# Attention part of a transformer block on one core: a batch change re-timed, keys sent once, table products in half arrays

## The chip, the cores and the metric

The kernel runs on one core of one Trainium2 chip. A core has five engines that run their own instruction streams and meet at semaphores: TensorE (PE in the profile, its weight loads as PEld), VectorE (DVE), ScalarE (ACT), GpSimd (POOL) and SyncE (SP), which here only issues transfers. The metric is the device time of one execution in microseconds (us), lower is better. The kernel before took 2520.7 us, the median of three runs (2520.62 to 2525.5).

## The reference

The input is 4 images of 32 x 32 positions with 384 channels. The first half of the block is attention with 12 heads of 32 channels, and a bias on the scores that is made of the query and two tables, one for the distance in rows and one for the distance in columns. The second half is a mixture of experts on the result, which the change does not touch. Cut to what matters:

```python
x = x + conv_ref(ln_c(x), ...)
    # conv_ref: hw = 1024 tokens of each image, 12 heads of 32
    q, k, v = heads(x @ Wq + bq), heads(x @ Wk + bk), heads(x @ Wv + bv)
    attn = einsum('bqd,bkd->bqk', q, k) / sqrt(32)
    attn = attn + einsum('bhwc,hkc->bhwk', rq, Rh)[..., None] \
                + einsum('bhwc,wkc->bhwk', rq, Rw)[..., None, :]
    out = softmax(attn) @ v
    return out @ Wp + bp
t = x + ffn_ref(ln_t(x), ...)     # shared expert + 2 of 3 routed experts
```

`ln_c` subtracts the mean over the 384 channels of a token and divides by the root of the variance plus 1e-6.

## The kernel before, in words

`attention` handles one image (a "batch") after the other; `experts` follows and is the same in both kernels. In a batch the 12 heads go in 3 groups of 4, and each group in 2 halves of 512 queries. That makes 4 x 3 x 2 = 24 units. A unit has 32 slots: 8 key tiles of 128 keys times 4 heads. In a slot TensorE makes the scores of one key tile and one head as two products (L885 with the high parts of the split numbers, L886 with the low parts and the bias rows); ScalarE takes the exponential into a tile `PT` (L654). Two slots of lag later TensorE multiplies four heads' `PT` with V (L898, 128 x 32 weights, so that four heads stand abreast in the array).

Beside its slots each unit carries work for the units behind it, in fixed slots:

- the row maxima of the next unit: TensorE makes the scores once more with keys and queries swapped (L867), DVE reduces them (L757), folds the two halves (`nm_min`, L761), TensorE turns the result (L871, item "nm"), and DVE and a transfer put it into the queries' extra row (`nmT`, L746, L515). The slots that follow read that row;
- the q product of the unit after next, from it the table products "G" (L786 with `rel_g`: 4 tiles of 128 queries, each three products of 128x512), which ScalarE takes out of the bank (L633) into `g_flat`; SP writes `g_flat` to memory and reads it back skewed (L500, L511), TensorE turns it ("bt", L850) into rows of Q;
- in the first half of a group the k product of the next group, in the second half its v product; k and q go to memory and come back with heads in other partitions (L442 to L457, L469 to L487);
- the softmax divisor of the unit before ("den", L907): GpSimd adds the `PT` of key tiles 0 to 6 in `psum_acc` (L586, 24 additions in a unit), and ones times `psum_acc` plus ones times the last key tile gives the sums; then DVE's reciprocal, ScalarE's and DVE's split of the result, and the output product ("proj");
- at a batch change, spread over the units 6b+3, 6b+4 and 6b+5: the next image is loaded (L407) in two loads of four 128-token tiles into the same home `xt`, statistics are taken by DVE and GpSimd (L682, L686, L537, L539), DVE normalises (L693), and TensorE turns the eight tiles ("T", L808) into `xT`, which the k, q and v products read.

All these products but the scores share two "misc" banks. A bank is free again when DVE has done the item's "lo" step (for "T" `xT_lo`, L719).

`timetable()` writes the order by hand: `put(item, pe=n, act=n, ve=n, gp=n, sp=n)` files an item under a slot number on each engine, and within a slot a fixed rule sorts. Each engine then runs its list in order and waits on semaphores. SP is one queue in order too: a transfer whose source isn't ready holds all behind it. The tables of numbers at the top (`MAX_AT`, `G_AT`, `K_AT`, `K_LATE`, `T_AT` ...) are the slots. The k product that belongs to the next batch has slots of its own, `K_LATE`, since its input is turned late.

Of the kernel before, what the change touches and what calls it, by code (L numbers as in the profile page):

```python
# [43 lines left out]
SUMMED = 7  # L44
# [12 lines left out]
T_AT = (24, 25, 26, 28, 32 + 7, 32 + 8, 32 + 12, 32 + 16)  # L57
# [3 lines left out]
def timetable():  # L61
# [33 lines left out]
    for t in range(QT):  # L95
        put(("G", 0, t), pe=z + 10 + t)
        put(("hi", "G", 0, t), act=z + 11 + t)
        both(("T", 0, 4 + t), z + 11 + t, 1, 2)
# [23 lines left out]
    for t in range(QT):  # L122
        put(("G", 1, t), pe=z + 31 + 2 * t)
        put(("hi", "G", 1, t), act=z + 32 + 2 * t)
# [7 lines left out]
    for u in range(NU):  # L132
# [28 lines left out]
        if v < NU:  # L161
# [5 lines left out]
            for t in range(QT):  # L167
                n = at + G_AT[t]
                put(("G", v, t), pe=n)
                put(("hi", "G", v, t), act=n + 1)  # L170
            put(("gout", v), sp=n + 1)
            put(("gin", v), sp=n + 5)
# [16 lines left out]
        if h == 0 and gi + 1 < NG:  # L189
            k_at = K_AT if (gi + 1) % GROUPS else K_LATE  # L190
# [7 lines left out]
            put(("kin", gi + 1), sp=n + (4 if (gi + 1) % GROUPS else 6.5))  # L198
        if h == 1 and gi + 1 < NG:
            for half in range(HALVES):  # L200
                product(("v", gi + 1, half), at + V_AT[half])
                put(("lo", "v", gi + 1, half), ve=at + V_AT[half] + 1)
                put(("vt", gi + 1, half), pe=at + VT_AT[half])
                put(("lo", "vt", gi + 1, half), ve=at + VT_AT[half] + 1)
        if h == 1 and gi + 2 < NG:
            put(("wload", gi + 2), sp=at + V_AT[1] + 1)
        if h == 1 and gi % GROUPS == 1 and gi + 2 < NG:
            tb = gi // GROUPS + 1
            put(("x", tb, 0), sp=at + 8)
            put(("ln", tb, 0), ve=at + 16, gp=at + 16)  # L210
            put(("x", tb, 1), sp=at + 29)
            put(("ln", tb, 1), ve=at + 32 + 2, gp=at + 32 + 2)
            for t in range(TT):
                n = at + T_AT[t]
                put(("norm", tb, t), ve=n - 1)
# [50 lines left out]
NORM = number(ORDER["ve"], lambda s: s[0] == "norm")  # L266
# [13 lines left out]
def attention(nc, x, wq, bq, wk, bk, wv, bv, wp, rel_h, rel_w, w_split, k_rows, q_rows, g_rows, x_mid, bank):  # L280
    ctx = ExitStack()
    with ctx:
# [23 lines left out]
        rel_g = sb("rel_g", [P, 2, 2, HG, REL + 1], F32R)  # L306
# [9 lines left out]
        rstd = sb("rstd", [P, 4])  # L316
        mhalf = sb("mhalf", [P, 4])
# [37 lines left out]
        ln_rstd = sem("ln_rstd")  # L355
        xn_ready = sem("xn_ready")
# [35 lines left out]
        def _(sp):  # L392
# [8 lines left out]
            def run(steps):  # L401
                for s in steps:
                    if s[0] == "x":
                        tb, quad = s[1:]
                        sp.wait_ge(misc_full, done(("T", tb, 3) if quad else ("T", tb - 1, TT - 1)))
                        sp.sem_inc(dma_carry, 1)
                        sp.dma_start(xt[:, :, :], tiles(x, tb * TT + 4 * quad, 4)).then_inc(x_in, 16)  # L407
# [26 lines left out]
                    elif s[0] == "kout":  # L434
                        gi, h = s[1:]
                        sp.wait_ge(misc_free, freed(("k", gi, h)))
                        if gi >= 2:
                            sp.sem_inc(dma_carry, 1)
                            sp.wait_ge(k_moved, (gi - 1) * 32)
                        cols = slice(h * HALF, h * HALF + HALF)  # L440
                        high, low = k_rows[gi % 2, 0:2 * P * TOK], k_rows[gi % 2, 2 * P * TOK:3 * P * TOK]
                        sp.dma_start(high.rearrange("(p a n) -> p a n", a=2, n=TOK)[:, :, cols],  # L442
                                     staging[:, 0, 1:2, :].broadcast_to([P, 2, HALF]).bitcast(F32)).then_inc(k_out[h], 16)
                        sp.dma_start(low.rearrange("(p n) -> p n", n=TOK)[:, cols], staging[:, 1, 1].bitcast(F32)).then_inc(k_out[h], 16)
                    elif s[0] == "kin":
                        gi = s[1]
                        for h in range(HALVES):
                            sp.wait_ge(k_out[h], (gi + 1) * 32)
# [5 lines left out]
                        high, low = k_rows[gi % 2, 0:2 * P * TOK], k_rows[gi % 2, 2 * P * TOK:3 * P * TOK]  # L454
                        sp.dma_start(K[0:2 * D, gi % 2, :, A, :].bitcast(F32),
# [1152 lines left out]
```

## Time and profile before

| what | value |
|---|---|
| median of three runs | 2520.7 us (2520.62 to 2525.5) |
| the profiled execution's own time | 2524.44 us |
| its span in the trace | 2522.7 us |
| busy share: PE, DVE, ACT, POOL | 90%, 51%, 39%, 56% |
| units of attention | from 101.3 us to about 1397 us |
| a unit without a batch change | 50.4 us and up |
| the three units of a batch change | 58.2, 60.4 and 59.2 us |

The page's busy shares are averages over two very different halves. The unit times are the distances between successive L871 products, of which each unit has one, and a view of stretches gives for each unit the busy time of every engine. "PEclk" in it is the share of full speed that TensorE's clock was granted. In a timeline row the numbers are the start, the duration, the engine, and the instruction with its shapes; "x3" says that three neighbours are drawn as one row, and the bracket at the end says how long the engine had stood idle before it and what it waited for.

### The profile page before, as it was taken

The numbers are of one execution on the slowest core, as the hardware profiler recorded it, in microseconds if no ns is written. First come the engines' busy times: TensorE is split into PE (matmuls) and PEld (weight loads), VectorE is DVE, ScalarE is ACT, GpSimd is POOL, SyncE is SP. The second block draws the span as 40 slices with busy tenths as digits, with TensorE's granted clock in tenths as the row PEclk, the third lists the DMA queues.
The fourth block names the chain that finished last, engine by engine and source line by source line (L and its number), as shares of the span: only waits on it lengthen the run. The fifth ranks groups of instructions, "written<-read, shape, count | busy, mean of one in ns | idle before, by whom it ended". The sixth has DMA issues, their size and how long they took to land. (4 is left out here: it accounts for less than half of the span.)

```text
span 2522.7 us, 30624 instructions
## 1 busy us (share of the span) xinstructions
PE 2268.0 (90%) x11056; PEld 1653.6 (66%) x11056; DVE 1286.2 (51%) x2239; ACT 995.7 (39%) x1593; POOL 1420.3 (56%) x1007
## 2 busy tenths in 40 slices
PE   4799888999889998899898299999999999999997
PEld 2455545555455555455554188888888888888886
DVE  5566666666656666566674345544323323323232
ACT  2254444444445454444544123222334333343341
POOL 4166555666456565566558412212686776777763
PEclk8699999999999999999999589999999999999999
DMA  6444433535244443436410421211444444544542
GB/s 217 97 115 112 105 92 91 153 86 128 72 108 120 129 120 82 103 91 167 119 47 7 161 63 39 51 51 26 164 132 139 137 124 130 153 114 132 140 104 25
DMA packets 252870, 267.77 MB, mean 106 GB/s; under 512 B 120880, under 2 KB 212784, under 8 KB 245424
## 3 DMA queue, kind: packets, MB, share of 16 engines
q1 hardware_dynamic: 227344, 173.65, 26.5%
q0 software_dynamic: 25376, 92.17, 13.0%
q8 instruction: 88, 1.44, 0.2%
q14 instruction: 62, 0.51, 0.1%
HBM read 169.43 MB, written 96.13 MB: 105 GB/s over the span
## 5 line engine op out<-in xcount | busy, mean ns | idle before, releaser
L654 ACT ACTIVATE PT<-bank 128x512 f32<-128x512 f32 x768 | 455.8, 597 | 665.8 <-PE bank L886 638.3
L757 DVE TENSOR_REDUCE nm<-bank 128x1 f32<-128x512 f32 x768 | 518.7, 686 | 332.7 <-PE bank L867 331.2
L586 POOL TENSOR_TENSOR psum_acc<-psum_acc,PT 128x512 f32<-128x512 f32 x480 | 606.1, 1289 | 113.0 <-ACT PT L654 108.5
L1435 DVE TENSOR_TENSOR bank<-bank,gated 128x512 f32<-128x512 f32 x156 | 109.2, 700 | 565.5 <-PE bank L1468 565.3
L1468 PE MATMUL bank<-hT_hi,ws_hi 128*128 128x512 f32 x936 | 369.8, 395 | 22.3 <-POOL ws_lo L1124 17.8
L867 PE MATMUL bank<-K,Q 128*128 128x512 f32 x768 | 331.7, 447 | 58.4 <-DMA Q<-q_rows 40.2
L1124 POOL TENSOR_TENSOR ws_lo<-raw,ws_hi 128x2304 fp32r<-128x2304 f32 x57 | 304.0, 5346 | 121.9 <-ACT ws_hi L1219 121.5
L1468 PE MATMUL bank<-hT_hi,ws_lo 128*128 128x512 f32 x936 | 370.9, 396 | 0.0
L1468 PE MATMUL bank<-hT_lo,ws_hi 128*128 128x512 f32 x936 | 370.4, 396 | 0.0
L586 POOL TENSOR_TENSOR psum_acc<-PT 128x512 f32<-128x512 f32 x96 | 129.5, 1355 | 387.7 <-ACT PT L654 384.6
L885 PE MATMUL bank<-Q,K 128*128 128x512 f32 x768 | 320.8, 418 | 20.2 <-DMA Q<-nmT 19.7
L867 PEld LDWEIGHTS bank<-K,Q 128*128 128x128 f32 x768 | 146.5, 194 | 270.3 <-DVE nm L757 124.6
L886 PE MATMUL bank<-Q,K 128*128 128x512 f32 x768 | 306.8, 400 | 0.0
L1243 ACT ACTIVATE gated<-bank 128x512 f32<-128x512 f32 x156 | 93.4, 599 | 365.2 <-PE bank L1468 365.2
L1468 PE MATMUL bank<-ws_hi,hid_hi 128*128 128x384 f32 x624 | 218.6, 350 | 0.0
L1468 PEld LDWEIGHTS bank<-hT_hi,ws_hi 128*128 128x128 f32 x936 | 178.4, 191 | 60.7 <-POOL ws_lo L1124 19.8
L898 PE MATMUL bank<-PT,V 128*32 128x512 f32 x1536 | 213.4, 629 | 3.0 <-ACT PT L654 3.0
L1468 PE MATMUL bank<-ws_hi,hid_lo 128*128 128x384 f32 x624 | 213.3, 342 | 0.0
L1468 PE MATMUL bank<-ws_lo,hid_hi 128*128 128x384 f32 x624 | 212.5, 341 | 0.0
L1468 PEld LDWEIGHTS bank<-hT_hi,ws_lo 128*128 128x128 f32 x936 | 177.6, 190 | 37.8
L1468 PEld LDWEIGHTS bank<-hT_lo,ws_hi 128*128 128x128 f32 x936 | 178.1, 190 | 33.8
L885 PEld LDWEIGHTS bank<-Q,K 128*128 128x128 f32 x768 | 148.2, 193 | 70.0 <-DMA Q<-nmT 23.5
(178 smaller groups left out, 3158.5 us busy)
## 6 DMA issues: line engine op xcount, KB each, us to landing
g_rows<-g_flat SPq DMA_DIRECT2D x192, 128.0 KB, 2.6
Q<-q_rows SPq DMA_DIRECT2D x72, 256.0 KB, 4.5
k_rows<-staging SPq DMA_DIRECT2D x24, 512.0 KB, 3.1
q_rows<-staging SPq DMA_DIRECT2D x24, 512.0 KB, 3.1
K<-k_rows SPq DMA_DIRECT2D x12, 1024.0 KB, 7.9
g_skewed<-g_rows SPq DMA_DIRECT2D x192, 64.0 KB, 2.7
out<-ring SPq DMA_DIRECT2D x9, 768.0 KB, 4.0
w_hi<-w_split SPq DMA_DIRECT2D x33, 192.0 KB, 3.5
```

What stands on the lines that cost most here:

```text
L586: nc.gpsimd.tensor_tensor(psum_acc[:, j, :], slot(s[1] - 1) if kt == 1 else psum_acc[:, j, :], slot(s[1]), ALU.add).then_inc(sum_done, 1)
L654: nc.scalar.activation(PT[:, n % PT_BUFS, :], st_ps[n % ST_BANKS][:, :], ACT.Exp).then_inc(exp_done, 1)
L757: nc.vector.tensor_reduce(nm[:, i % 2, i // 2:i // 2 + 1], mx_ps[i % 2][:, :], AX.X, ALU.max, negate=True).then_inc(mx_done, 1)
L867: mm(mx_ps[i % 2][:, :], Q[:, h, A, j, t * P:t * P + P], K[:, gi % 2, j, A, keys], start=True, stop=True).then_inc(mx_full, 1)
L885: mm(ps[:, :], K[:, gi % 2, j, A, keys], Q[:, h, A, j, :], start=True, stop=False)
L886: mm(ps[:, :], K[:, gi % 2, j, B, keys], Q[:, h, B, j, :], start=False, stop=True).then_inc(s_full, 1)
L898: last = mm(pv_ps[j * D:j * D + D, :], V[:, gi % 2, kt, j * D:j * D + D], PT[:, (HG * s[1] + j) % PT_BUFS, :], start=kt == 0, stop=kt == K ...
L1124: nc.gpsimd.tensor_tensor(ws_lo[:, n % 2, m, :], raw[:, m, :], ws_hi[:, n % 2, m, :].bitcast(F32), ALU.subtract).then_inc(ws_ready, 1)
L1243: nc.scalar.activation(gated[:, K % 2, :], g_ps[K % 2][:, :], ACT.Silu).then_inc(gated_done, 1)
L1435: nc.vector.tensor_tensor(u_ps[K % 2][:, :], u_ps[K % 2][:, :], gated[:, K % 2, :], ALU.mult).then_inc(hid_done, 1)
L1468: last = mm(out, a, c, start=first and n == 0, stop=final and n == len(ops) - 1)
```

## The change

1. **Batch change.** The second four tiles of the next image no longer wait for `xt`: they get a second home `x_second`, which is `g_flat` without its first quarter. So the second load moves from slot 29 to slot 21, statistics to slots 11 and 27, and the turns `T` to slots 22 to 39 (39 is slot 7 of the second unit) instead of 24 to 48. G of the unit that follows waits until the last turn has read `g_flat`. The late places of the k product go (`K_LATE`): it now stands at slots 9 and 16 in every group, and its way back 4 slots on. The v product gets earlier places in one unit.
2. **Normalisation** of the images behind the first moves from DVE to ScalarE: x * rstd + away, with away = -mean * rstd from two more small GpSimd operations.
3. **Keys sent once.** The high part of k was written to memory twice (a transfer of 512 KB and one of 256 KB per half); now both parts go in one transfer of 512 KB, and three transfers instead of two read them back, two of them into every second partition.
4. **Table products.** G is made two tiles at a time: a "double" takes both misc banks, one for heads 0 and 1 and one for heads 2 and 3. Each product uses 64 rows of the array (two heads) and 256 columns, 12 products in a double, 24 in a unit.
5. **Sums.** GpSimd adds all 8 key tiles (28 additions in a unit), and the divisor needs ones times `psum_acc` alone.

```diff
-SUMMED = 7
+SUMMED = 8
...
-G_AT = (10, 11, 13, 14)
+G_AT = (11, 13)
...
-K_AT, K_LATE = (9, 16), (17, 22)
+K_AT = (9, 16)
...
+X_AT, LN_AT = (1, 21), (11, 27)
+T_AT = (22, 24, 25, 26, 29, 31, 33, 39)
...
-            put(("kin", gi + 1), sp=n + (4 if (gi + 1) % GROUPS else 6.5))
+            put(("kin", gi + 1), sp=n + 4)
...
-                put(("norm", tb, t), ve=n - 1)
+                put(("norm", tb, t), act=n - 1)
...
+        x_second = g_flat[:, 1:4, :].rearrange("p t n -> p (t n)").rearrange("p (t n) -> p t n", n=C)
+        xn = lambda tb, t: x_second[:, t - 4, :] if tb and t >= 4 else xt[:, t % 4, :]
...
-                        sp.dma_start(high.rearrange("(p a n) -> p a n", a=2, n=TOK)[:, :, cols],
-                                     staging[:, 0, 1:2, :].broadcast_to([P, 2, HALF]).bitcast(F32)).then_inc(k_out[h], 16)
-                        sp.dma_start(low.rearrange("(p n) -> p n", n=TOK)[:, cols], staging[:, 1, 1].bitcast(F32)).then_inc(k_out[h], 16)
+                        sp.dma_start(k_rows[gi % 2].rearrange("(p a n) -> p a n", a=2, n=TOK)[:, :, cols],
+                                     staging[:, :, 1, :].bitcast(F32)).then_inc(k_out[h], 16)
...
+                        for row in (0, 1):
+                            sp.dma_start(K[row:2 * D:2, gi % 2, :, A, :].bitcast(F32), parts[0]).then_inc(k_moved, 16)
+                        sp.dma_start(K[0:D, gi % 2, :, B, :].bitcast(F32), parts[1]).then_inc(k_moved, 16)
...
+                    nc.gpsimd.tensor_tensor(away[:, :], mv[:, :, 0], rstd[:, :], ALU.mult).then_inc(ln_away, 1)
+                    gp.wait_ge(ln_away, 2 * n - 3)
+                    nc.gpsimd.tensor_scalar(away[:, :], away[:, :], -1.0, None, ALU.mult).then_inc(ln_away, 1)
...
+                        if (double, pair) == (0, 0) and u % UNITS == 0 and u:
+                            act.wait_ge(misc_full, done(("T", u // UNITS, TT - 1)))
...
+                    nc.scalar.activation(xn(tb, t), xn(tb, t), ACT.Identity, bias=away[:, t % 4:t % 4 + 1],
+                                         scale=rstd[:, t % 4:t % 4 + 1]).then_inc(xn_ready, 1)
...
-                    split_mm(ps[:, :], [(staging[:, 0, h, cols], staging[:, 1, h, cols], wide(rel_g[:, 0]), wide(rel_g[:, 1]))]
-                             ).then_inc(misc_full, 1)
+                    both = (misc_ps[(MISC[s] - 1) % MISC_BANKS], ps)
+                    for t2 in range(2):
+                        t = 2 * double + t2
+                        cols, to = slice(t * P, t * P + P), slice(t2 * 2 * P, (t2 + 1) * 2 * P)
+                        for n, (a, c) in enumerate(((0, 0), (0, 1), (1, 0))):
+                            for heads in range(2):
+                                rows = slice(heads * 2 * D, (heads + 1) * 2 * D)
+                                last = mm(both[heads][:, to], staging[rows, a, h, cols], wide(rel_g[rows, c]), start=n == 0, stop=n == 2)
...
-                    for last_kt in range(2):
-                        for j in range(HG):
-                            of = PT[:, (HG * (u * KT + KT - 1) + j) % PT_BUFS, :] if last_kt else psum_acc[:, j, :]
-                            last = mm(ps[j * D:j * D + D, :], ones[:, :], of, start=not last_kt, stop=last_kt == 1)
+                    for j in range(HG):
+                        last = mm(ps[j * D:j * D + D, :], ones[:, :], psum_acc[:, j, :], start=True, stop=True)
```

SP's list in the middle unit of the first batch change (6b+4), from the k product's way out to the queries' way back. `k_rows`, `g_rows` and `q_rows` are in memory, K and Q on the chip. Before:

```order
L442 DMA k_rows<-staging 256x1x512
L444 DMA k_rows<-staging 128x512
L511 DMA g_skewed<-g_rows 128x4x32 x8
L442 DMA k_rows<-staging 256x1x512
L444 DMA k_rows<-staging 128x512
L515 DMA Q<-nmT 1x16x128
L455 DMA K<-k_rows 64x4x1024
L457 DMA K<-k_rows 32x4x1024
L480 DMA Q<-q_rows 64x2x512 x2
```

After:

```order
L452 DMA k_rows<-staging 256x1x512
L508 DMA g_rows<-g_flat 32x4x256 x8
L452 DMA k_rows<-staging 256x1x512
L519 DMA g_skewed<-g_rows 128x4x32 x8
L465 DMA K<-k_rows 32x4x1024 x2
L466 DMA K<-k_rows 32x4x1024
L523 DMA Q<-nmT 1x16x128
L488 DMA Q<-q_rows 64x2x512 x2
```

The keys' way back moved from behind the transfer of the maxima (`Q<-nmT`) to ahead of it, and the skewed tables moved behind both halves of the keys' way out.

DVE's list at the end of the first unit of that batch change (6b+3), around `nm_min`. Before:

```order
L719 TENSOR_TENSOR xT_lo<-bank,xT_hi 128x3x128
L693 TENSOR_SCALAR xt<-xt,mv,rstd 128x384
L757 TENSOR_REDUCE nm<-bank 128x1
L734 COPY V<-bank 128x512
L719 TENSOR_TENSOR xT_lo<-bank,xT_hi 128x3x128
L757 TENSOR_REDUCE nm<-bank 128x1
L761 TENSOR_TENSOR nm_min<-nm 128x16
L719 TENSOR_TENSOR xT_lo<-bank,xT_hi 128x3x128
L693 TENSOR_SCALAR xt<-xt,mv,rstd 128x384
L752 TENSOR_TENSOR xres<-bank,xres 128x384
L746 CAST nmT<-bank 16x128
```

After:

```order
L742 TENSOR_TENSOR xT_lo<-bank,xT_hi 128x3x128
L780 TENSOR_REDUCE nm<-bank 128x1
L742 TENSOR_TENSOR xT_lo<-bank,xT_hi 128x3x128
L780 TENSOR_REDUCE nm<-bank 128x1
L784 TENSOR_TENSOR nm_min<-nm 128x16
L705 BN_STATS stats<-g_flat 128x6 x4
L709 BN_AGGR mv<-stats 128x2 x4
L742 TENSOR_TENSOR xT_lo<-bank,xT_hi 128x3x128
L775 TENSOR_TENSOR xres<-bank,xres 128x384
L769 CAST nmT<-bank 16x128
```

The normalisations have left this engine, and the statistics of the second four tiles (eight operations) stand between `nm_min` and the cast of the maxima.

TensorE's list at the table products of an ordinary unit. Before, one tile's product between two slots:

```order
L786 MATMUL bank<-rel_g,staging 128x512 x3
L885 MATMUL bank<-Q,K 128x512
L886 MATMUL bank<-Q,K 128x512
L867 MATMUL bank<-K,Q 128x512
L786 MATMUL bank<-rel_g,staging 128x512 x3
```

After, a double of two tiles:

```order
L873 MATMUL bank<-rel_g,staging 128x256 x12
L917 MATMUL bank<-Q,K 128x512
L918 MATMUL bank<-Q,K 128x512
L899 MATMUL bank<-K,Q 128x512
L917 MATMUL bank<-Q,K 128x512
```

Four groups of three products in a unit became two groups of twelve.

## Rows read from the trace of the kernel before

**Rows 1.** The page's first line.
```profile
span 2522.7 us, 30624 instructions
```
**Rows 2.** Stretches (us; PE, PEld, DVE, ACT, POOL busy; clock; DMA): batch change, plain unit.
```profile
251.70:309.90 58.20, 51.13 (x255) 30.70 (x254) 38.59 (x65) 26.55 (x47) 33.94 (x28) 0.97 0.43 104
309.90:370.30 60.40, 52.80 (x251) 31.82 (x251) 41.17 (x67) 27.60 (x49) 32.09 (x28) 0.94 0.32 88
370.30:429.50 59.20, 48.97 (x245) 30.45 (x245) 34.53 (x51) 25.41 (x44) 33.06 (x26) 0.94 0.45 103
429.50:479.90 50.40, 47.82 (x236) 28.57 (x237) 32.67 (x49) 25.48 (x44) 30.93 (x25) 1.00 0.41 105
```
**Rows 3.** Timeline of PE: four waits in that batch change.
```profile
300.45 0.52 PE L808 MATMUL bank<-ident,xt 128*128 128x128 f32 x3 [0.99 <-DVE xt L693]
306.97 0.55 PE L808 MATMUL bank<-ident,xt 128*128 128x128 f32 x3 [1.38 <-DVE V L734]
334.81 0.66 PE L808 MATMUL bank<-ident,xt 128*128 128x128 f32 x2 [2.64 <-DVE xt L693]
383.01 0.80 PE L867 MATMUL bank<-K,Q 128*128 128x512 f32 x1 [8.38 <-DMA Q<-q_rows]
```
**Rows 4.** Timeline of SP's queue ahead of the last of them.
```profile
371.74 0.63 SPq L455 DMA_DIRECT2D K<-k_rows  x1
```
**Rows 5.** One line's instructions on DVE, then on ACT: count, then ns min/median/max.
```profile
L682 DVE BATCH_NORM_STATS2 stats<-xt x24: 541/545/564, 286.3 to 992.6; 128x6 f32<-128x384 f32 x24
L609 ACT ACTIVATE xT_hi<-bank x32: 483/486/491, 11.7 to 1019.7; 128x384 fp32r<-128x384 f32 x32
```
**Rows 6.** Timeline of PE: the divisor's products and the next slot.
```profile
439.30 1.07 PE L907 MATMUL bank<-psum_acc,ones 128*32 128x512 f32 x8
440.19 1.04 PE L907 MATMUL bank<-PT,ones 128*32 128x512 f32 x8
441.16 0.50 PE L885 MATMUL bank<-Q,K 128*128 128x512 f32 x1
```
**Rows 7.** The line of `nm_min`: its durations, and who waited for it.
```profile
L761 DVE TENSOR_TENSOR nm_min<-nm x24: 175/523/5406, 101.0 to 1344.8; 128x16 f32<-128x16 f32 x24
  PE bank L871: 18.1, 11
```
**Rows 8.** Timeline: `nm_min` of one unit, then of the last, with GpSimd beside it.
```profile
429.52 0.27 PE L871 MATMUL bank<-ident,nm_min 128*16 128x128 f32 x1 [1.47 <-DVE nm_min L761]
...
1344.00 6.17 POOL L586 TENSOR_TENSOR psum_acc<-psum_acc,PT 128x512 f32<-128x512 f32 x5
1344.79 5.41 DVE L761 TENSOR_TENSOR nm_min<-nm 128x16 f32<-128x16 f32 x1
1350.35 0.37 PE L871 MATMUL bank<-ident,nm_min 128*16 128x128 f32 x1 [4.88 <-DVE nm_min L761]
```
**Rows 9.** Timeline of PE: one tile's table product and the slot behind it.
```profile
281.34 0.86 PE L786 MATMUL bank<-rel_g,staging 128*128 128x512 f32 x3
282.04 0.39 PE L885 MATMUL bank<-Q,K 128*128 128x512 f32 x1
```
**Rows 10.** Timeline of PE in `experts`: products of 8 columns with a weight load each.
```profile
1469.39 0.25 PE L1490 MATMUL bank<-rw,hT_hi 128*128 128x8 f32 x1
1469.50 0.25 PE L1491 MATMUL bank<-rw,hT_lo 128*128 128x8 f32 x1
```
**Rows 11.** Timeline of PE: an ordinary product, then eight that share the array in fours.
```profile
429.86 0.40 PE L886 MATMUL bank<-Q,K 128*128 128x512 f32 x1
430.19 1.06 PE L898 MATMUL bank<-PT,V 128*32 128x512 f32 x8
431.18 0.44 PE L786 MATMUL bank<-wp_hi,on_hi 128*128 128x384 f32 x1
```
**Rows 12.** Timeline of PE: the divisor's products of the last unit.
```profile
1393.91 1.94 PE L907 MATMUL bank<-psum_acc,ones 128*32 128x512 f32 x8 [2.35 <-POOL psum_acc L586]
1395.59 1.96 PE L907 MATMUL bank<-PT,ones 128*32 128x512 f32 x8
```

More of the change, by code:

```diff
@@ L197, in timetable @@
                 put(("kout", gi + 1, half), sp=n + (1.5 if half == 0 else 2))
-            put(("kin", gi + 1), sp=n + (4 if (gi + 1) % GROUPS else 6.5))
+            put(("kin", gi + 1), sp=n + 4)
         if h == 1 and gi + 1 < NG:
+            v_at, vt_at = (V_EARLY, VT_EARLY) if gi % GROUPS == 1 and gi + 2 < NG else (V_AT, VT_AT)
             for half in range(HALVES):
[L201 to L204, printed above, removed]
+                product(("v", gi + 1, half), at + v_at[half])
+                put(("lo", "v", gi + 1, half), ve=at + v_at[half] + 1)
+                put(("vt", gi + 1, half), pe=at + vt_at[half])
+                put(("lo", "vt", gi + 1, half), ve=at + vt_at[half] + 1)
         if h == 1 and gi + 2 < NG:
@@ L627, in _ @@
                     elif item[0] == "G":
-                        u, t = item[1:]
-                        if t == 0 and u:
+                        u, double, pair = item[1:]
+                        if (double, pair) == (0, 0) and u:
                             act.wait_ge(g_out, u * 8 * 16)
-                        if t == 0 and u >= 3:
+                        if (double, pair) == (0, 0) and u >= 3:
                             act.wait_ge(o_done, u - 2)
-                        nc.scalar.activation(g_flat[:, t, :], ps[:, :], ACT.Copy).then_inc(misc_hi, 1)
+                        if (double, pair) == (0, 0) and u % UNITS == 0 and u:
+                            act.wait_ge(misc_full, done(("T", u // UNITS, TT - 1)))
+                        to = g_flat[:, 2 * double:2 * double + 2, :].rearrange("p t (a n) -> p t a n", a=2)[:, :, :, pair * P:pair * P + P]
+                        nc.scalar.activation(to, ps[:, :].rearrange("p (t a n) -> p t a n", t=2, a=2), ACT.Copy).then_inc(misc_hi, 1)
                     elif item[0] == "bt":
@@ L834, in _ @@
                 elif s[0] == "G":
[L835 removed]
+                    u, double, pair = s[1:]
                     h = u % HALVES
[L837 to L843 removed]
+                    if pair == 0:
+                        if double == 0:
+                            pe.wait_ge(misc_free, freed(("q", u)))
+                            if u == 0:
+                                pe.wait_ge(rel_ready, 1 + 2 * HG)
+                        continue
+                    both = (misc_ps[(MISC[s] - 1) % MISC_BANKS], ps)
[6 more added lines that the diff above has]
+                                last = mm(both[heads][:, to], staging[rows, a, h, cols], wide(rel_g[rows, c]), start=n == 0, stop=n == 2)
+                                if t2 == 1 and n == 2:
+                                    last.then_inc(misc_full, 1)
                 elif s[0] == "bt":
```

92 lines of the change are left out of this document (47 added, 45 removed).

## The prediction

> **What bounds the kernel now.** I read the page's first line, then the stretches unit by unit, then the waits of TensorE in the slow units, then what stands ahead of them on SP, DVE and GpSimd. The profiled execution took 2524.44 us, 1.7 more than its span [rows 1] and 3.7 more than the median of the three runs (2520.7); the sum is made against 2524.4 and moved down by 3.7 at the end. Of the stretches the reader is to see that TensorE is busy 47.82 of 50.40 us in a plain unit, at full clock, while DVE, ACT and POOL are busy 25 to 33 us: such a unit is bound by what TensorE has to issue [rows 2]. The units of a batch change take 58.2, 60.4 and 59.2 us, so 7.8, 10.0 and 8.8 more, 26.6 per change and 80 in the three changes [rows 2]. There TensorE waits: 0.99, 1.38 and 2.64 us at turned tiles, and 8.38 us in one piece for a transfer [rows 3]. That piece is the wait for queries whose way back SP issued behind that of the keys, and the keys' went out at 371.74, already in the third unit [rows 4].
>
> **The change part by part.**
>
> A, the batch change. In the order, the keys' way back now stands ahead of the transfer of the maxima, in the second unit, some ten slots (16 us at 50.4/32 each) earlier. The transfers need about 9 to 11 us (371.74 to 383.01 for the keys and the queries behind them [rows 3, 4]), so they land with room, and the 8.38 us wait goes whole. The third unit, 59.2, then comes to about 50.7: −8.5. In the second unit TensorE waited 2.64 us at one turn, whose normalisation could not start before the home `xt` was free; with five of eight turns done within the first unit, only one turn (slot 7) is left in it, and the k product moves up by 8 and 6 slots. I take 60.4 to 53: 7.4 us off, the rest of 2.6 standing for the one turn and the k and q products that still wait on it. In the first unit there is no gain: it takes the waits for five to seven turns in place of three or four. New there is that DVE does eight statistics operations between `nm_min` and the cast of the maxima: four of 0.545 [rows 5] and four short ones, some 2.5 us, with the next turn's `xT_lo` queued behind; and that ScalarE's normalisation of the fifth tile waits at slot 28 for GpSimd's moments, which wait for these statistics. Behind it on ScalarE are the exponentials, and TensorE waits for them. I take +2 for that, and −2 for the earlier first turns. ScalarE's normalisation itself costs about what its 128x384 evacuation does, 0.486 [rows 5], eight in a batch change, 4 us on an engine busy 26 of 58 us [rows 2]; without that cover it would cost 4 a change, 12 in all. Sum of A: −16 a change, −47 in all. Bounds: −25 if only the wait of 8.38 goes, three times; −75 if nearly all of the 80 go.
>
> B, the divisor. The products with the last key tile go: from 440.19 to 441.16, 0.97 us less the return to ordinary products, which stays [rows 6]. 0.9 x 23 units = −21, on the path, since TensorE is what bounds these units. Bounds −14 (the pair of halves overlapping more than seen) and −23.
>
> C, GpSimd's extra key tile: four more additions of 1.23 (6.17 for five) in a unit [rows 8], 4.9 us on an engine busy 31 of 50.4 [rows 2]: hidden as load. But the additions now reach beyond slot 28, where DVE folds the maxima. This operation takes 0.175 us at its shortest and 5.4 at its longest, and TensorE waited 18.1 us for it in 11 units [rows 7]. The longest lies exactly inside five additions back to back, 1344.00 to 1350.17 [rows 8]; 1.47 is the common wait. Behind the fold in DVE's list are the cast of the maxima and the next evacuations, behind L871 on TensorE the next slots. An addition more directly behind the last makes the fold wait about 1.23 more in some ten of the 24 units: +12, and where a wait passes 2 us the granted clock fell to 0.94 in that stretch [rows 2, 3], some +3: +15. Bounds 0 (the fold slips in between) and +60 (2.5 in each of 24).
>
> The rule that speaks against this part is in the Trainium skill, "SBUF — State Buffer", section "Who interferes with whom": an operation of VectorE with two inputs in SBUF and one of GpSimd that reads SBUF exclude each other for the whole instruction. The trace agrees, since the fold ended only as GpSimd's run of additions did [rows 8]; by the rule the wait ends with the first addition and not with the run, which the 4.88 us show otherwise.
>
> D, the table products. One tile's took 281.34 to 282.04, 0.70 us for three products, 2.8 a unit [rows 9], 0.233 for a product of 512 columns. New are 24 products of 256 columns on half of the rows. No row shows half rows. Nearest are the products that stand abreast in the array in fours: eight ran from 430.19 to 431.18, 0.99, where eight in a row at 0.233 would take 1.86 [rows 9, 11]; going in and out cost about 0.33. From these: if the two halves run abreast, 12 pairs at 0.117 and twice 0.33, 2.06 a unit, −0.74; if one after the other, 24 x 0.117 + 0.66 = 3.47, +0.67; if load and stream stand in series, 0.11 for a load with a short product [rows 10] and 0.117, 24 x 0.227 = 5.4, +2.6. A double also needs both misc banks free, and gives them back only when ScalarE has taken two banks; I add 0.75 a unit, an estimate between nothing and two evacuations of some 0.5 each [rows 5]. So per 24 units: 0, +34, or +80. I take +5, near the first, the row of products abreast being the nearest.
>
> By "TensorEngine Tiling (Array Packing)" in the Trainium skill, section "Key Properties", tiles work independently but a change of tiling mode drains the engine; the rows of L898 agree with both, and by it D would be the first case.
>
> E, the end. The last unit waits for GpSimd's sums already, 2.35 us [rows 12], so four more additions of 1.23 come fully on the path, +5, and the products with the last tile, 1.7 there (1393.91 to 1395.59 for the like ones), go: +3.
>
> F, keys once: 256 KB less per half on transfers that nobody in a plain unit waits for: 0. At the start, where ScalarE waits for the first half's way out, −1.
>
> Sum: −47 −21 +15 +5 +3 −1 = −46, 2478.4 in the profiled execution's terms, 2475 as a median.
>
> **The rivals.**
>
> R1, slower: products on half of the rows load and stream in series. Then D is +80 and not +5: 2475 + 75 = 2550. It decides from about 0.17 us per product: the other parts give −51, or 2.1 a unit, and (2.8 − 0.75 + 2.1) / 24 is 0.17. For it, L1490 and L1491 show 0.11 us from one load to the next even with a stream of 8 columns [rows 10]; against it, the loads of L898 run while others stream [rows 11].
>
> R2, loads one after the other, streams hidden: D is +34. 2475 + 29 = 2504. For it, the same 0.11 between loads; the change brings twice as many loads.
>
> R3, only the long wait goes: the first two units keep their excess, since turns wait for statistics and these for GpSimd. A is −25: 2475 + 22 = 2497. For it, the first unit's order with eight statistics operations ahead of the cast; against it, the home that is now free.
>
> R4, the change does not do what it says: the keys still land late, since the q product waits for the last turn at slot 7 and G's first evacuation waits for that too, and the kernel stays in the waits of before: A about 0, 2522, same.
>
> R5, the fold of the maxima waits in every unit as in the last one [rows 8]: 4.88 x 24 = 117, less the 18.1 of now, +99 against +15: 2559. It turns the sum from about 3.3 us a unit. Against it, GpSimd has 19 us of idle in a plain unit [rows 2].
>
> **How the numbers follow.** My sum 50%, R2 17%, R3 14%, R1 8%, R4 7%, R5 4%. The prediction is 2475. The forecast's own range is 2455 to 2492, from A −60 to −35 with C 0 to +25. To hold 8 in 10 the range goes to 2445 below (A at −75) and 2510 above (R2 and R3 in it). About 0.2% (5 us) is what a measurement can tell from no change. Faster: my sum, R2, R3, less some for two of them together, 0.81. Same: 0.07. Slower: R1, R5 and part of R4, 0.12.
>
> **What would show it.** The distances of successive L871 products: the three units of a change at about 58, 53 and 51, and no wait over 2 us for the queries at the product of the maxima. The divisor's row alone, 1.06, followed directly by the slot. A double of twelve products at about 1 us (abreast), 1.7 (one after the other) or 2.7 (in series). The waits of L871's successor for the fold: a sum of about 30 us in place of 18.1. PEclk of the plain units at 1.00. The prediction is wrong if the plain units grow above 50.4, which only C or D can do, or if the first unit of the change grows above 62.

## The result

The changed kernel takes 2504.5 us, the median of five runs (2497.9 to 2508.1), against 2524.9 for the kernel before beside it; the ratio is 0.9919 with a 95% interval of 0.9898 to 0.9941. It is 0.8% faster, 20 us, where 46 were forecast.

The profiled execution took 2506.65 us. The page after, its first line and its busy times:

```profile
span 2504.7 us, 31045 instructions
PE 2247.3 (90%) x11152; PEld 1625.5 (65%) x11152; DVE 1271.2 (51%) x2215; ACT 1007.5 (40%) x1617; POOL 1543.8 (62%) x1115
```

The stretches of the kernel after that answer to [rows 2]: the first batch change, a plain unit of half 0, a plain unit of half 1 (length; PE, PEld, DVE, ACT, POOL busy; granted clock; DMA share; GB/s):

```profile
253.80:313.80 60.00, 51.45 (x261) 29.78 (x260) 39.62 (x71) 29.34 (x52) 40.03 (x36) 0.97 0.44 112
313.80:374.00 60.20, 52.53 (x252) 30.08 (x252) 34.97 (x53) 29.28 (x52) 37.30 (x32) 0.92 0.31 78
374.00:427.20 53.20, 48.77 (x249) 28.84 (x248) 34.51 (x51) 25.31 (x44) 38.13 (x31) 0.97 0.44 101
427.20:477.70 50.50, 46.44 (x240) 27.50 (x240) 32.63 (x49) 25.39 (x44) 35.81 (x29) 1.00 0.37 93
477.70:532.80 55.10, 49.83 (x249) 29.62 (x248) 34.50 (x51) 25.30 (x44) 38.08 (x31) 0.94 0.60 155
```

The reader is to see two things. The plain unit of half 0 is as long as before, 50.5 us, though TensorE is busy 1.4 us less. And of this batch change only the third unit became clearly shorter. From the distances of the L903 products (L871 before), summed over like units:

| units | before | after | change |
|---|---|---|---|
| three first of a batch change | 174.8 | 181.4 | +6.5 |
| three second | 182.4 | 175.0 | −7.4 |
| three third | 179.7 | 160.5 | −19.1 |
| seven plain of half 0 | 352.9 | 353.6 | +0.7 |
| five plain of half 1 | 264.3 | 265.5 | +1.1 |

So all of the gain, 20 us, is in the batch changes, and the plain units lost two. The five plain units of half 1 took 52.9 us on the mean already in the kernel before, and not 50.4.

### The profile page after: what moved, and what is told of

Read it like the earlier page. It is cut to its first block and busy times, and to the rows that moved or that the text cites. A ratio compares the mean times of both kernels' runs of the same rounds, so it can differ in the third digit from the quotient of the medians.

```text
span 2504.7 us, 31045 instructions
## 1 busy us (share of the span) xinstructions
PE 2247.3 (90%) x11152; PEld 1625.5 (65%) x11152; DVE 1271.2 (51%) x2215; ACT 1007.5 (40%) x1617; POOL 1543.8 (62%) x1115
## 5 line engine op out<-in xcount | busy, mean ns | idle before, releaser
L599 POOL TENSOR_TENSOR psum_acc<-psum_acc,PT 128x512 f32<-128x512 f32 x576 | 725.3, 1284 | 145.0 <-ACT PT L670 139.2
L917 PE MATMUL bank<-Q,K 128*128 128x512 f32 x768 | 326.5, 425 | 27.8 <-DMA Q<-nmT 25.4
L918 PE MATMUL bank<-Q,K 128*128 128x512 f32 x768 | 308.1, 401 | 0.0
```

The source lines that it names most:

```text
L599: nc.gpsimd.tensor_tensor(psum_acc[:, j, :], slot(s[1] - 1) if kt == 1 else psum_acc[:, j, :], slot(s[1]), ALU.add).then_inc(sum_done, 1)
L917: mm(ps[:, :], K[:, gi % 2, j, A, keys], Q[:, h, A, j, :], start=True, stop=False)
L918: mm(ps[:, :], K[:, gi % 2, j, B, keys], Q[:, h, B, j, :], start=False, stop=True).then_inc(s_full, 1)
```

## The experiments

Sixteen kernels ran, on three chips. All times are medians of five rounds or more, with the ratio to the kernel before on the same chip and its 95% interval. A worth that is the difference of two ratios is uncertain by some 6 to 8 us either way (an estimate from the two intervals), so that the small ones need the unit lengths of the traces beside them.

**Each part undone alone.** `u_time` has the old home and the old slots:

```diff
-X_AT, LN_AT = (1, 21), (11, 27)
+X_AT, LN_AT = (8, 29), (16, 34)
-T_AT = (22, 24, 25, 26, 29, 31, 33, 39)
+T_AT = (24, 25, 26, 28, 32 + 7, 32 + 8, 32 + 12, 32 + 16)
```

> The changed kernel with part 1 alone undone: one home for the next image, old slots for loads, statistics and turns, late k product at a batch change; ScalarE still normalises, parts 3 to 5 stay. If the prediction's step A were right (the batch change is worth 47 us, the other parts nothing), this is 2504.5 + 47 = 2551, slower than the kernel before. If A is the step that failed, as the units say (batch-change units 20 us shorter in all, of which 9 units x 0.9 are the divisor's), this is about 2504.5 + 12 = 2517, and its three units of a batch change are near 58, 60 and 59 again.

Measured 2513.1, 0.9969 (0.9958 to 0.998). Against 0.9919, part 1 is worth 0.005, 12.6 us, and not 47 (which was the forecast for parts 1 and 2 together). Its first units take 54.2, 54.7 and 56.0 us, shorter than in either kernel.

`u_sum` has `SUMMED = 7` and both halves of the divisor:

> The changed kernel with part 5 alone undone: GpSimd adds 7 key tiles, the divisor takes the eighth from PT. By the prediction's B and C with E (-21, +15, +3) it is 3 us slower: 2507. By the trace after, in which the fold of the maxima waits no longer than before in the ordinary units (1.47 against 1.49 us), C is nothing and only B and the end count: 2504.5 + 21 - 5 = 2520.

Measured 2514.1, 0.9973 (0.9961 to 0.9986): part 5 is worth 13.6 us, between the two.

`u_g` has one tile at a time, at slots 10, 11, 13 and 14:

> The changed kernel with part 4 alone undone: one tile at a time, three products of 512 columns on all rows, at slots 10, 11, 13, 14. By the prediction's D (+5 of which the stream gives back 18 and the bank waits cost 18) it is 5 us faster or the same: 2500. The rival is that the stream's gain was fully real and the waits would have been there anyway: then 2504.5 + 12 = 2517. In this kernel's units of half 0 the waits of 1.23 and 0.94 us at the first table product and the next product should be 0.46 and 0.27 again.

Measured 2493.8, 0.989 (0.9875 to 0.9905): without the pairs the kernel is some 7 us faster, just clear of the noise. Its plain units of half 0 take 49.8 us, and their two waits are 0.46 and 0.27 us again.

`u_keys` sends the high part of the keys twice, as before:

> The changed kernel with part 3 alone undone: the high part of k written twice, read back in two transfers. By the prediction's F it is the same, 2504 to 2506. The rival is that three transfers into every second partition hold up the small transfer of the maxima behind them (TensorE's waits for it grew from 43.2 to 57.8 us): then this is some 10 us faster, 2494, and those waits fall back to about 45.

Measured 2509.4, 0.9949 (0.9934 to 0.9965): part 3 is worth about 7.5 us by the ratios and 5 by the medians, where the prediction gave it 1, and the rival fell. The traces do not show where this comes from: TensorE's waits for the maxima are 31.6 us in place of 25.4, but the plain units of half 1 are shorter (261.0 in sum against 265.5).

`u_norm` has DVE normalise:

> The changed kernel with part 2 alone undone: DVE normalises the later images. The prediction gave ScalarE's normalisation no price and no gain: then 2504.5. By the first unit of the kernel with the old batch change (54.2 to 56.0 with ScalarE normalising, 58.2 to 58.4 before, of which 1 is the divisor's) it is worth about 2.5 us in a change: then 2504.5 + 7 = 2512.

Measured 2510.0, 0.9943 (0.9923 to 0.9963): some 6 us, nearer to the second number but not clear of the noise. The first units, which that number was worked out from, are 0.4 us longer each and not 2.5.

The five worths add up to 33 and not to 20 (12.6 + 13.6 + 7.5 + 6 − 7). With the noise of each that alone does not show that the parts take from each other. The next runs look for what they may share.

**What TensorE waits for in the units of half 1.** In the kernel after, SP's queue at the end of a unit of half 0:

```profile
466.06 0.52 SPq L452 DMA_DIRECT2D k_rows<-staging  x1
466.69 5.78 SPq L519 DMA_DIRECT2D g_skewed<-g_rows  x8
472.99 1.29 SPq L465 DMA_DIRECT2D K<-k_rows  x2
474.33 0.59 SPq L466 DMA_DIRECT2D K<-k_rows  x1
478.36 0.58 SPq L523 DMA_DIRECT2D Q<-nmT  x1
```

and TensorE in the unit that follows:

```profile
484.82 0.79 PE L917 MATMUL bank<-Q,K 128*128 128x512 f32 x1 [3.26 <-DMA Q<-nmT]
```

The maxima, 8 KB, leave at 478.36 behind 1.5 MB of keys and land at 484.8, so TensorE stands 3.26 us; the score product behind it takes 0.79 in place of 0.50. Behind the wait TensorE ran at the lower of its two clock levels for a while, as the stretch shows (granted clock 0.50; it is 1.00 on either side):

```profile
484.20:490.80 6.60, 5.98 (x19) 2.90 (x20) 1.33 (x2) 2.38 (x4) 0.00 (x0) 0.50 1.06 295
```

That is an estimated 3.3 us (half of 6.6) on top of the waits, and together they account for most of the 55.1 us. `f_kin` put the keys ahead of the tables:

```diff
-            put(("kin", gi + 1), sp=n + 4)
+            put(("kin", gi + 1), sp=n + 2.5)
```

> The changed kernel with one transfer order turned: the three transfers that bring the keys back stand ahead of the eight that bring the skewed tables back (slot 18.5 instead of 20). Theory: the transfer of the maxima lands late because the keys' 1.5 MB, issued 5.4 us ahead of it, still move; issued some 3.7 us earlier they are done, TensorE's waits for it fall from 57.8 to about 30 us and with them the half-clock stretches behind them: 2504.5 - 20 = 2484. Rival: the bytes in flight at that point are only exchanged (tables in place of keys), and nothing is won: 2500 to 2508.

Measured 2536.1, 1.0046 (1.003 to 1.0063): worse than the rival, slower than the kernel before. Its first two rows of TensorE's waits (what for, total us, times, longest), between 100 and 1400 us:

```profile
PE bank L882 <- DMA g_skewed<-g_rows: 35.8, 11, 4.9
PE bank L903 <- DVE nm_min L784: 19.3, 11, 6.1
```

The wait for the maxima became a wait for the tables. `f_g` moved the k product to free the banks around the doubles:

```diff
-K_AT = (9, 16)
+K_AT, K_CHANGE = (8, 17), (9, 17)
```

> The changed kernel with the k product's slots at 8 and 17 instead of 9 and 16 (9 and 17 at a batch change), so that both misc banks are free earlier ahead of the first double of table products and longer behind the second. Theory: the table products' own stream gained, and the waits for two free banks took it back, 1.23 and 0.94 us in a unit of half 0 where 0.46 and 0.27 stood before; without them these units fall from 50.5 to about 49: 2504.5 - 13 = 2491. Rival: what limits these units is not the bank but DVE, and another wait of the same length takes its place: 2504.

Measured 2524.7, 1.0009 (0.9996 to 1.0021), 20 us above the changed kernel and outside both numbers. Its two plain units:

```profile
431.00:480.15 49.15, 46.63 (x241) 27.67 (x242) 32.82 (x49) 25.26 (x44) 35.26 (x29) 1.00 0.31 81
480.15:536.60 56.45, 49.04 (x250) 29.38 (x250) 34.50 (x51) 25.30 (x44) 38.12 (x31) 0.94 0.62 163
```

and the same row of waits, in the kernel after and then in this one:

```profile
PE bank L917 <- DMA Q<-nmT: 25.4, 11, 3.8
```

```profile
PE bank L917 <- DMA Q<-nmT: 52.2, 12, 5.7
```

The unit of half 0 became 1.35 us shorter, as the theory said, and the unit of half 1 longer by as much: the maxima landed no earlier, so TensorE only reached the wait sooner. They landed even later, 58.2 us after the start of the unit of half 0 in place of 57.5: with the second k product a slot later, the keys left 2.0 us later in the unit. What was saved in half 0 is paid back, with more, in the units that follow: the five plain ones of half 1 are 11.2 us longer in sum, the three first ones of a batch change 12.6.

`f_ln` spread the statistics of the second four tiles:

```diff
+            for t in range(4):
+                put(("lns", tb, t), ve=at + (23, 24, 25, 26)[t])
             put(("ln", tb, 1), ve=at + LN_AT[1], gp=at + LN_AT[1])
```

> The changed kernel with the statistics of the second four tiles spread: one of the four at each of the slots 23 to 26, the four short ones alone left at slot 27. Theory: the eight operations in a row at slot 27 cost the first unit of a batch change 2.7 us on TensorE (the turn's xT_lo is queued behind them) and some more through ScalarE, which waits 3.6 us for GpSimd's moments; spread they cost about 3 us less in each of three changes: 2504.5 - 9 = 2495. Rival: they delay the maxima instead, and the unit stays at 60 to 61 us: 2504.

Measured 2503.8, 0.9929 (0.9908 to 0.995): no gain, as the rival said. The wait at the L903 product fell from 2.71 to 1.27 us, and those at the turns around it and for the maxima grew; the first units take 59.3 to 59.8 us, 0.9 less on the mean and not 3.

**Keys in halves.** `f_kh` brings each half of the tokens back as soon as its product is out, the first half in a stretch in which SP had nothing to do:

```diff
-            put(("kin", gi + 1), sp=n + 4)
+            put(("kin", gi + 1, 0), sp=at + k_at[0] + 3)
+            put(("kin", gi + 1, 1), sp=n + 4)
```

> The changed kernel with the keys brought back in two halves of the tokens: the first half's 768 KB at slot 12, as soon as its product is out, the second half's at slot 20 as before. Theory: what the units of half 1 wait for is the transfer path (keys, tables, then the maxima in one queue at the end of the unit of half 0), so taking 768 KB out of the crowded stretch shortens TensorE's waits for the maxima from 25.4 us in 11 waits to some 10, and these five plain units from 265 to about 258: 2504.5 - 12 = 2492. Rival: the early transfers sit ahead of the tables' way out in SP's queue, the tables come late as in the run before with 35.8 us of waits for them, and it is 2504 or more.

Measured 2480.8, 0.9814 (0.9791 to 0.9837), 24 us under the changed kernel where 12 were expected. The five plain units of half 1 gave the 12 (265.5 to 252.4 in sum); the rest came from the third and first units of the batch changes, which the expectation had not counted. Its two plain units:

```profile
419.60:470.10 50.50, 46.49 (x240) 27.50 (x241) 32.64 (x49) 25.39 (x44) 35.78 (x29) 1.00 0.42 109
470.10:520.70 50.60, 46.84 (x250) 28.50 (x250) 34.55 (x51) 25.33 (x44) 38.17 (x31) 1.00 0.54 153
```

The unit of half 1 is 50.6 us at full granted clock, and all five are between 50.1 and 50.6. The third units of the batch changes are at 50.6 as well. The maxima now land 1.8 to 2.0 us after their issue in all 24 units; in the changed kernel it was up to 7.0. So the wait for the maxima was the transfer path's, and taking bytes out of the crowded stretch ended it.

Three combinations followed. `f_kh_g` adds the k slots of `f_g`, `f_kh_g16` the k slots 8 and 16 (9 and 16 at a batch change):

> The same with the k product at slots 8 and 17 (9 and 17 at a batch change). Alone these slots made the units of half 0 1.4 us shorter and those of half 1 2.2 us longer. Theory: with the transfers off the end, the 1.4 us stay won: 2492 - 14 = 2478, units of half 0 at 49.1. Rival: the second half's keys, a slot later, are what counts and not the bytes: waits for the maxima stay near 50 us, 2515 to 2525.

Measured 2478.0, 0.9807 (0.9787 to 0.9828): units of half 0 at 49.1, but waits for the maxima of 21.7 us again; both theories held in part. That the number was met is luck, since it was reckoned from 2492 and not from the 2480.8 of `f_kh`. It also shows that not the bytes alone count: here the second half's keys leave 2.0 us ahead of the maxima (468.48 and 470.46), in `f_kh` 5.6 (465.19 and 470.74).

> Keys in two halves, paired table products, the k product at slots 8 and 16 (9 and 16 at a batch change): the wait of 1.23 us ahead of the first double goes, that of 0.94 behind the second stays, and the second half's keys leave as early as in the changed kernel. Units of half 0 at 49.3, of half 1 at 50.5 without waits for the maxima: 2480.8 - 9 = 2472. Rival: the units of half 1 wait for the maxima again as with slots 8 and 17 (21.7 us): 2478.

Measured 2473.4, 0.9812 (0.979 to 0.9834). This run and the three under the next heading came on another chip than `f_kh`, and there the two measures differ: by the ratio it is the same as `f_kh`, by the medians 7 us and by the spans of the traces 8.5 us under it. For the next three I give the medians, which the spans bear out (7, 10 and 19 us for 10, 9 and 17); the ratios would give 17, 15 and 10. Units of half 0 are at 50.1 and not 49.3: a good part of the wait moved on. No wait for the maxima is left among the long ones, so the rival fell.

> Keys in two halves, the table products one tile at a time as before the change (part 4 undone, which gave 7 us), the statistics spread over slots 23 to 26 (3 us in the profile). If these add up: 2493.8 - 12 - 2 = 2480. If part 4 undone already removed the same waits for the maxima: 2490.

> Keys in two halves, paired table products with the k product at 8 and 17, statistics spread. If theory holds: 2476, the fastest of these four. If the second half's keys count and not the bytes: 2510 to 2520.

These gave 2473.6 (0.9794, 0.9773 to 0.9814) and 2475.2 (0.9799, 0.9778 to 0.982), not told apart. The first is 6 us under the lower of its numbers, the second meets its first number without being the fastest.

**The parts once more, with that wait gone.**

> Keys in two halves, and part 1 (the batch change) undone. Undoing part 1 alone cost 12.6 us where the prediction had 47. If the transfers swallowed the rest of step A, undoing it costs clearly more once they are off the path: 2480.8 + 25 or more = 2506 or more. If step A failed by itself, by what the first and second units of a change gained in waits, it costs the same 12 us as before: 2493.

Measured 2491.1, 0.988 (0.9861 to 0.99): part 1 is worth 10 us here, about as little as before. Its batch change, and then that of `f_kh`:

```profile
248.70:302.70 54.00, 48.66 (x259) 29.13 (x258) 37.16 (x62) 28.33 (x51) 39.23 (x34) 1.00 0.39 100
302.70:361.50 58.80, 50.06 (x257) 29.61 (x257) 36.75 (x62) 30.17 (x54) 37.95 (x34) 0.97 0.34 84
361.50:419.50 58.00, 48.59 (x251) 29.23 (x250) 34.48 (x51) 25.32 (x44) 38.19 (x31) 0.94 0.42 102
```

```profile
250.30:308.80 58.50, 49.71 (x262) 29.20 (x262) 39.63 (x71) 29.34 (x52) 40.06 (x36) 0.99 0.40 105
308.80:369.00 60.20, 52.55 (x252) 30.19 (x253) 34.99 (x53) 29.29 (x52) 37.27 (x32) 0.92 0.35 89
369.00:419.60 50.60, 46.83 (x249) 28.47 (x249) 34.51 (x51) 25.33 (x44) 38.15 (x31) 1.00 0.38 93
```

The new placement wins 7.4 us in the third unit and pays 4.5 in the first and 1.4 in the second. Over the three changes it is −22.3, +12.3 and +1.9, together −8.

> Keys in two halves, and part 5 (the eighth key tile on GpSimd) undone. Undoing it alone cost 13.6 us where the prediction's step B had 21 and the end takes back 3. If TensorE's 0.9 us in each unit of half 1 was spent at the wait for the maxima, it costs more now: 2480.8 + 18 = 2499. If the fold of the maxima (step C) ate it, it stays at 2494 or below.

Measured 2489.8, 0.9872 (0.9851 to 0.9894): 9 us, under both. A plain unit of half 0 is 51.13 with the longer divisor and 50.53 without.

> Keys in two halves, and part 4 (paired table products) undone, nothing else. If the pairs cost their bank waits alone, the twelve units of half 0 fall by 0.7 and those of half 1 rise by nothing: 2480.8 - 8 = 2473. If the pairs' shorter stream is worth something in half 1, where no wait stands ahead of them, half of that comes back: 2477.

Measured 2463.3, 0.9773 (0.9752 to 0.9795): 17 us under `f_kh`, the fastest of all, and 41 under the changed kernel. Its plain units of half 0 fell by 0.68, those of half 1 hardly; the second units of the batch changes fell by 1.0, 5.0 and 1.9, of which 1.4 each are waits, and the product that marks the first unit (L903 in the changed kernel) stands at 97.3 us in place of 100.9. That place lies between 97.2 and 103.0 us in the sixteen runs, and no run shows why. It is the changed kernel with keys in halves and with the table products of the kernel before. `f_kh_ug` differs from it only by the spread statistics, and its first units take 61.1 to 63.2 us in place of 57.9 to 58.3.

## Why the prediction was wrong, step by step

**A, the batch change: the step that failed.** The forecast was −16 a change: −8.5 in its third unit, −7.4 in its second, nothing in its first. Against `u_time`, which differs from the kernel after in this part alone, the three third units are 18.2 us shorter in sum, the second ones 5.2 shorter, and the first ones 16.4 longer: −2.3 a change. Against the kernel before, with the other parts in the numbers, it is as follows.

The wait of 8.38 us did go, and the keys and queries landed in time. But the keys did not leave 16 us earlier. In the kernel before they left 61.9 us into the second unit (371.74 [rows 4]), in the kernel after 55.4 us into it, since the eight transfers of the tables go ahead of them, and the maxima leave behind them:

```profile
363.00 6.02 SPq L519 DMA_DIRECT2D g_skewed<-g_rows  x8
369.21 1.29 SPq L465 DMA_DIRECT2D K<-k_rows  x2
374.67 0.58 SPq L523 DMA_DIRECT2D Q<-nmT  x1
```

In place of the long wait stands, in the third unit of the kernel after:

```profile
379.98 0.50 PE L917 MATMUL bank<-Q,K 128*128 128x512 f32 x1 [2.11 <-DMA Q<-nmT]
```

so the third units gained 6.4 us each and not 8.5; `f_kh`, with 50.6, shows that the rest was to be had.

The second units were put at −7.4 and gave −2.5. The wait of 2.64 us at a turn went, and so did one of 2.28 for queries, but the same stretch now waits at the products around it; in the kernel after:

```profile
339.77 0.50 PE L809 MATMUL bank<-xT_hi,w_hi 128*128 128x512 f32 x1 [1.94 <-DVE staging L749]
348.82 0.97 PE L873 MATMUL bank<-rel_g,staging 64*128 64x256 f32 x12 [1.24 <-DVE staging L749]
```

The waits of the unit shown sum to 7.4 us in both kernels, and those of the three second units only fell from 23.8 to 22.2. I had carried the difference between 60.4 and a plain unit over as if only the turn caused it, and not counted that the misc banks are now asked for by turns, k products and doubles at once; `f_kh_ug0`, without the doubles, has 6.0 us of waits there. The granted clock does the rest: with the same 7.4 us of waits the second unit shown took 60.2 us at 0.92, the other two 57.4 at 0.97.

The first units were put at nothing and are 2.2 longer. The two places named in the prediction are there. On TensorE, then on DVE:

```profile
313.82 0.38 PE L903 MATMUL bank<-ident,nm_min 128*16 128x128 f32 x1 [2.71 <-DVE xT_lo L742]
```

```profile
310.52 1.93 DVE L705 BATCH_NORM_STATS2 stats<-g_flat 128x6 f32<-128x384 f32 x4
312.95 0.38 DVE L709 BATCH_NORM_AGGREGATE mv<-stats 128x2 f32<-128x6 f32 x4 [0.50 <-DVE stats L705]
```

and on ScalarE:

```profile
315.35 0.71 ACT L674 ACTIVATE g_flat<-g_flat,away,rstd 128x384 f32<-128x384 f32 x1 [3.61 <-POOL away L552]
```

They were mis-sized: +2 for them and −2 for earlier turns were taken, and against the old placement with all else equal the first unit costs 4.1 (`f_kh` against `f_kh_time`). TensorE's waits make 3.4 of these, 2.1 of them at the L903 product. Undone alone, the part is worth 12.6 us, and 10 with the transfers out of the way, so the gain was not swallowed later: it never arose. This was the rival R3 in kind, "only the long wait goes", which had 14%; at −25 it too was too high.

**B, the divisor.** Mis-sized. The products in the kernel after:

```profile
437.01 1.06 PE L937 MATMUL bank<-psum_acc,ones 128*32 128x512 f32 x8
438.01 0.50 PE L917 MATMUL bank<-Q,K 128*128 128x512 f32 x1
438.35 0.40 PE L918 MATMUL bank<-Q,K 128*128 128x512 f32 x1
438.74 0.50 PE L899 MATMUL bank<-K,Q 128*128 128x512 f32 x1
```

From the first of them to the next slot it is 1.00 in place of the 1.86 from 439.30 to 441.16 [rows 6], 0.86 less as forecast. But the product two places on now starts 0.39 behind its neighbour, where it was 0.23 (441.49 and 441.72 in the kernel before), the next one 0.33 in place of 0.24, and a whole unit is only 0.61 shorter (`f_kh_sum` against `f_kh`): 14 us over 23 units, not 21. In the changed kernel it is there too (51.1 us for a plain unit of half 0 in `u_sum`, 50.5 after); against the kernel before it cannot be seen, since the waits of D at the banks take as much.

**C, the fold.** The wait did not grow in ordinary units. Its rows in the kernel after, to be read against [rows 7]:

```profile
L784 DVE TENSOR_TENSOR nm_min<-nm x24: 174/514/6676, 100.3 to 1326.1; 128x16 f32<-128x16 f32 x24
  PE bank L903: 19.5, 11
```

19.5 us in 11 times against 18.1 in 11. +15 was taken, the measured cost is +1.4, near the lower bound, and 1.2 of it is the last unit's (6.1 against 4.9). The additions of the eighth key tile did come directly behind the others, as feared, but the fold waits for one addition and not for the run of them. In the kernel after, GpSimd makes three additions back to back, and the fold starts in the second of them (the third row is that second addition by itself):

```profile
424.55 3.76 POOL L599 TENSOR_TENSOR psum_acc<-psum_acc,PT 128x512 f32<-128x512 f32 x3 [0.71 <-ACT PT L670]
426.02 1.07 DVE L784 TENSOR_TENSOR nm_min<-nm 128x16 f32<-128x16 f32 x1
425.80 1.26 POOL L599 TENSOR_TENSOR psum_acc<-psum_acc,PT 128x512 f32<-128x512 f32 x1
```

The addition under way ends at 427.06 and the fold at 427.09, while the third runs on to 428.31. So it is in 19 of the 24 units of either kernel. In four no addition was under way, and the fold took 0.18 us at most. Only in the last unit was it held through the whole run, 5.41 us before [rows 8] and 6.68 after; the prediction took that one row for the rule, and why this unit differs is open.

By the Trainium skill, "SBUF — State Buffer", section "Who interferes with whom", an operation of VectorE with two inputs in SBUF and one of GpSimd that reads SBUF exclude each other. The trace agrees in these 23 units, with the fold at 0.17 us alone and released 0.03 us behind the addition under way; the last unit was held longer than one addition.

**D, the table products.** The stream went as the first case said. A double in the kernel after:

```profile
452.50 0.98 PE L873 MATMUL bank<-rel_g,staging 64*128 64x256 f32 x12 [1.23 <-DVE staging L749]
453.40 0.50 PE L917 MATMUL bank<-Q,K 128*128 128x512 f32 x1
```

Twelve products take 0.90 us, so the two halves of the rows run abreast; R1 and R2 fell. (The prediction's 0.33 us for going in and out does not come out of [rows 11], where 0.99 less two times 0.233 is 0.52; measured it is 0.20, 0.90 less six pairs at 0.117.) The bracket is the price: 1.23 us for two free banks, and 0.94 at the next product. Together 1.44 us more than before in a unit of half 0 (2.17 against 0.46 and 0.27), in place of the 0.75 taken. The net was put at +5; `u_g` says +7, and `f_kh_ug0`, without the waits for transfers, +17, of which the seven plain units of half 0 hold 4.8 and the second units of the batch changes 7.9.

"TensorEngine Tiling (Array Packing)" in the Trainium skill, section "Key Properties", lets tiles work independently, and the 0.90 us agrees.

**E, the end.** From the last L903 product to the end of the last unit's divisor it is 49.6 us (1332.9 to 1382.5) against 47.2 (1350.35 to 1397.55): +2.4, forecast +3.

**F, keys once.** Put at −1 since nobody seemed to wait for these bytes. `f_kh` shows that somebody does: in half 1 TensorE waits for the maxima behind the keys. `u_keys` makes it −7.5, with an interval that nearly reaches zero, and its units do not show that the gain is in half 1.

**Rivals and chances.** R4 fell since the long wait went, R5 since the fold's waits stayed at 19.5 us. The sum outside A was put at +1 and came to about −8 (20.4 less the 12.6 of `u_time`): B, D and E lost against their terms or met them, C was put too dear, F and the normalisation too cheap. Neither of the two signs of being wrong appeared (50.5 us in a plain unit of half 0, 60.0 to 61.3 in the first units, under 62): both look for units that grow, and the forecast failed on units that did not shrink.

One thing that the forecast left out touches A and F alike: it took every unit for one that TensorE bounds, because TensorE is busy 47.8 of 50.4 us. That share is from a unit of half 0. In units of half 1 a transfer ended last already in the kernel before, whose row of TensorE's waits I had not read:

```profile
PE bank L885 <- DMA Q<-nmT: 19.7, 9, 2.9
```

After, the same row has 25.4 us in 11 waits.

Open is which of the moved operations the 4.1 us of the first unit hang on: spreading the statistics moved its waits and won little or lost (`f_ln`, `f_kh_ug`), and taking single turns out of it was not tried.

## What to carry to other kernels

When a unit of work hands something to the next through a transfer, measure which comes last at the handover before counting a saving: a faster engine reaches the same wait sooner, and 1.35 us saved in one unit came back in the next (`f_g`). Here the wait yielded to spreading the bytes and not to the one reordering that was tried: turning the order cost 31 us (`f_kin`), sending one half early gave 24 (`f_kh`). And when work is moved into another stretch, price that stretch's own shared resource (here two banks and one engine's queue) as if it were full.

## What the runs showed of the hardware

- Products on 64 rows of the array ran abreast in pairs, here with a bank each: 12 of 256 columns for two tiles in 0.90 us, where three of 512 on all rows took 0.70 us for one tile [rows 9].
- A transfer of 8 KB issued 4 us behind the last of 1.5 MB landed 6.4 us after its issue; with half of those bytes sent earlier it landed after 1.8 us (`f_kh`).
- A wait of TensorE can cost more than itself: the unit with the wait of 3.26 us was 4.5 us longer than the same unit of `f_kh` (55.1 against 50.6), with only 1.6 us more of waits in sum (5.28 against 3.67), and its granted clock was 0.50 for a stretch behind the wait. It need not: in `f_ln` a wait of 2.81 us that ended at 910.38 left the granted clock of its unit at 1.00, so that no limit such as the prediction's 2 us can be read from these runs.
- An operation of VectorE on two tiles in SBUF that met an addition of GpSimd ended 0.03 us behind that addition in 19 of 24 units, though the next addition had begun.
